# One projection instead of two for q and k: the rotary neighbour fetched by transfers within SBUF

**Trace summary.** One profiled execution on the slowest core, in us unless ns is written; L12 is line 12 of the kernel. 1 busy time (PEld: TensorE's weight loads), 2 busy tenths in 40 slices (PEclk: granted clock), 3 DMA queues, 4 the chain that ended last, 5 costly groups with the idle time before them and its releaser, 6 DMA issues.

```text
span 431.4 us, 10746 instructions
## 1 busy us (share of the span) xinstructions
PE 366.0 (85%) x3615; PEld 254.7 (59%) x3616; DVE 271.5 (63%) x726; ACT 169.4 (39%) x424; POOL 157.7 (37%) x217
## 2 busy tenths in 40 slices
PE   3687999999999999998798710399999999999992
PEld 1333545545444445444344410399999999999992
DVE  7576777885867868767463327166666666666650
ACT  1024536553555545544354510133333333333330
POOL 8343131334442435322213153024444444444332
PEclk9699999998999999999799965599999999999997
DMA  8143322214322230010101016202111111111200
GB/s 252 59 119 88 121 95 87 75 62 137 100 75 75 78 124 27 33 46 27 52 5 47 5 50 137 72 19 58 54 55 55 55 52 52 49 47 53 54 15 0
DMA packets 27846, 28.73 MB, mean 67 GB/s; under 512 B 6033, under 2 KB 21654, under 8 KB 27808
## 3 DMA queue, kind: packets, MB, share of 16 engines
q1 hardware_dynamic: 23872, 20.43, 15.9%
q0 software_dynamic: 2784, 6.32, 4.4%
q10 hardware_dynamic: 1152, 1.48, 1.2%
HBM read 16.26 MB, written 7.95 MB: 56 GB/s over the span
## 4 chain that ended last, share of the span: by engine, by line
PE 65%; DVE 11%; issue 6%; another core or an unknown queue 5%; ACT 4%; POOL 4%; DMA 4%; SPq 0%; POOLq 0%; DVEq 0%
PE ps_s L655 12%; PE ps_s L808 9%; PE ps_t L808 8%; PE ps_tt L819 8%; PE ps_o L819 8%; DVE nmax L951 7%; PE ps_o L703 4%; PE ps_a L624 3%; PE ps_t L674 3%; ACT ex L526 3%; PE ps_s L661 2%; PE ps_a L631 2%; DMA rows<-xr,rowi 2%; DMA xin<-in_x 2%
## 5 line engine op out<-in xcount | busy, mean ns | idle before, releaser
L526 ACT ACTIVATE ex<-ps_t 128x1024 f32<-128x1024 f32 x64 | 65.5, 1023 | 100.3 <-PE ps_t L686 84.3
L951 DVE TENSOR_REDUCE nmax<-ps_s 128x8 f32<-128x1024 f32 x62 | 75.8, 1223 | 39.8 <-PE ps_s L661 36.7
L655 PE MATMUL ps_s<-kblk,natq 32*128 32x512 f32 x248 | 71.8, 655 | 10.1 <-DVE nmax L951 6.3
L674 PE MATMUL ps_t<-qblk,natk 32*128 32x512 f32 x256 | 74.0, 655 | 1.7 <-ACT ex L526 1.2
L485 POOL DMA_INDIRECT out<-qblk x39 | 52.2, 1338 | 20.8 <-POOL gate L478 12.8
L1085 DVE COPY ex<-w 128x1032 f32 x39 | 27.2, 698 | 28.2 <-issue 27.8
L703 PE MATMUL ps_o<-ex,vaug 128*32 128x128 f32 x1024 | 42.0, 282 | 1.7 <-ACT oT L534 1.7
L808 PE MATMUL ps_s<-xn,ex 128*128 128x128 f32 x320 | 40.7, 282 | 0.0
L655 PEld LDWEIGHTS ps_s<-kblk,natq 32*128 32x128 f32 x248 | 19.0, 187 | 36.3 <-DVE nmax L951 25.6
L819 PE MATMUL ps_o<-w,kblk 128*128 x320 | 39.0, 275 | 0.0
L808 PEld LDWEIGHTS ps_s<-xn,ex 128*128 128x128 f32 x320 | 39.0, 199 | 0.0
(11 more groups left out here) (128 smaller groups left out, 582.4 us busy)
## 6 DMA issues: line engine op xcount, KB each, us to landing
qblk<-rows SPq DMA_DIRECT2D x39, 128.5 KB, 2.0
w<-in_L_ffn_W SPq DMA_DIRECT2D x8, 512.0 KB
cT<-in_ctxT SPq DMA_DIRECT2D x8, 256.0 KB, 2.7
xin<-in_x SPq DMA_DIRECT2D x8, 256.0 KB, 4.5
kblk<-natk SPq DMA_DIRECT2D x32, 64.0 KB
qblk<-natq SPq DMA_DIRECT2D x32, 64.0 KB, 2.0
nmr<-nmt SPq DMA_DIRECT2D x64, 4.0 KB
rows<-cols SPq DMA_DIRECT2D x5, 128.5 KB, 3.6
```

Of the source, the lines that this page charges most:

```text
L526: nc.scalar.activation(ex[:, r % EXB], ps_t[:].rearrange("p b (h l) -> p (b h) l", h=HQ), ACT.Exp, scale=SCALE).then_inc(exp_done, 1)
L655: mm(heads(s_bank(p), j), natq[g % 2][q, tok], kblk[g % 2][q, :, tok], start=True, stop=False, skip_group_check=True)
L674: mm(heads(ps_t, j), natk[g % 3][q, tok], qblk[g % 2][q, :, tok], start=True, stop=False, skip_group_check=True)
L951: nc.vector.tensor_reduce(nmax[m % 2][:, half * 2 * HQ:(half + 1) * 2 * HQ], bank[:].rearrange("p b (h l) -> p (b h) l", h=HQ), AX.X, ALU. ...
```

**Old kernel.**

| | before |
|---|---|
| median of 3 executions | 432.62 us (428.79 to 433.64) |
| profiled execution, its time | 433.24 us |
| profiled execution, its span | 431.4 us |
| TensorE matmul busy | 366.0 us, 85% |
| VectorE busy | 271.5 us, 63% |
| ScalarE busy | 169.4 us, 39% |
| POOL busy | 157.7 us, 37% |

**Task.**

```python
q = rotary(layernorm(x) @ Wq.T + bq)
k = rotary(ctx @ Wk.T + bk)
v = ctx @ Wv.T + bv
# rotary, per pair (a, b) of neighbouring features:
#   ra = a * cos - b * sin ;  rb = b * cos + a * sin
x = x + (softmax(causal(q k^T * 8**-0.5)) @ v) @ Wo.T + bo
x = x + two_experts_of_eight(layernorm(x))      # routed feed-forward, 512 hidden units
```

**Change tried.** For groups 1 to 7 the projections with the swapped weights are gone (group 0 keeps them). q or k is projected once into ps_a. VectorE makes the cosine product from it as before, and after that ScalarE copies it, with its bias, to raw in SBUF. Eight transfers on SyncE's queue fetch each partition's neighbour of the pair (partition k ^ 4 of each block of 8) from raw into swapped, POOL multiplies it by the sines, and POOL adds the halves. The key projection stands in round 0 instead of rounds 1 and 3, the query projection in round 5 instead of 5 and 7; q_blocks moves from round 1 to 2 and k_blocks from 5 to 6.

```diff
--- before.py
+++ after.py
@@ -75,6 +75,8 @@
         cT = [sb(f"cT{i}", [P, GT]) for i in range(2)]
         rot1 = sb("rot1", [P, GB, L])
         rot2 = sb("rot2", [P, GB, L])
+        raw = sb("raw", [P, GT])
+        swapped = sb("swapped", [P, GT])
         natk = [sb(f"natk{i}", [P, GT]) for i in range(3)]
         natq = [sb(f"natq{i}", [P, GT]) for i in range(2)]
         kblk = [sb(f"kblk{i}", [P, HQ, GT]) for i in range(2)]
@@ -174,6 +176,8 @@
         proj_ready = sem("proj_ready")
         cos_done = sem("cos_done")
         sin_done = sem("sin_done")
+        raw_in_sb = sem("raw_in_sb")
+        swap_in = sem("swap_in")
         k_rot = sem("k_rot")
         q_rot = sem("q_rot")
         kblk_in = [sem(f"kblk_in{i}") for i in range(2)]
@@ -326,6 +330,16 @@
                 for i in range(HQ):
                     sp.dma_start(qblk[g % 2][i::HQ, i, :], natq[g % 2][i::HQ, :]).then_inc(qblk_in[g % 2], 16)
 
+            def swap_rows(g, i, ways):
+
+                if 0 in ways:
+                    sp.wait_ge(raw_in_sb, 2 * (g - 1) + i + 1)
+                    if g >= 2 or i == 1:
+                        sp.wait_ge(sin_done, 2 * g + i)
+                for k in ways:
+                    to, of = k, k ^ HQ
+                    sp.dma_start(swapped[to::2 * HQ, :], raw[of::2 * HQ, :]).then_inc(swap_in, 16)
+
             def maxima_rows(m):
 
                 if m == 0:
@@ -346,9 +360,15 @@
             for r, n, t, g, h in all_rounds():
                 if t == 0 and batch(n + 1):
                     maxima_rows(n + 1)
-                if h == 1 and group(g + 1, 1):
+                if h == 2 and group(g + 1, 1):
                     q_blocks(g + 1)
-                if h == 5 and group(g + 2, 1):
+                if h == 2 and group(g + 2, 1):
+                    swap_rows(g + 2, 0, range(0, HQ))
+                if h == 3 and group(g + 2, 1):
+                    swap_rows(g + 2, 0, range(HQ, 2 * HQ))
+                if h == 7 and group(g + 2, 1):
+                    swap_rows(g + 2, 1, range(2 * HQ))
+                if h == 6 and group(g + 2, 1):
                     k_blocks(g + 2)
                 if h == 4 and group(g + 5, 4):
                     load_x(g + 5)
@@ -430,6 +450,7 @@
 
             def add_halves(g, i):
 
+                pool.wait_ge(cos_done, 2 * g + i + 1)
                 pool.wait_ge(sin_done, 2 * g + i + 1)
                 if i == 0 and g >= 3:
                     pool.wait_ge(st_ready, 16 * (g - 2))
@@ -441,6 +462,14 @@
                 nc.gpsimd.tensor_tensor(to[:], rot1[:].rearrange("p b l -> p (b l)"), rot2[:].rearrange("p b l -> p (b l)"),
                                         ALU.add).then_inc(done, 1)
 
+            def times_sin(g, i):
+
+                pool.wait_ge(swap_in, 128 * (2 * (g - 1) + i + 1))
+                pool.wait_ge((q_rot, k_rot)[i], g + i)
+                nc.gpsimd.tensor_tensor(rot2[:], swapped[:].rearrange("p (b l) -> p b l", b=GB),
+                                        sinT[:].rearrange("p (b l) -> p b l", b=1).to_broadcast((P, GB, L)),
+                                        ALU.mult).then_inc(sin_done, 1)
+
             def scatter(g, t):
 
                 pool.wait_ge(rowi_ready, g + 1)
@@ -457,8 +486,12 @@
             add_bo(0)
             for r, n, t, g, h in all_rounds():
                 if h == 0 and group(g + 1, 1):
+                    times_sin(g + 1, 1)
+                if h == 1 and group(g + 1, 1):
                     add_halves(g + 1, 1)
                 if h == 4 and group(g + 2, 1):
+                    times_sin(g + 2, 0)
+                if h == 5 and group(g + 2, 1):
                     add_halves(g + 2, 0)
                 if h == 1 and group(g + 2, 1):
                     rstd(g + 2)
@@ -503,6 +536,14 @@
 
                 act.wait_ge(xT_ready, g + 1)
                 nc.scalar.activation(xT[:], bank(g, "xT"), ACT.Copy).then_inc(xT_in_sb, 1)
+
+            def evac_raw(g, i):
+
+                act.wait_ge(proj_ready, 2 * (g + 1) + i + 1)
+                act.wait_ge(cos_done, 2 * g + i + 1)
+                if g >= 2 or i == 1:
+                    act.wait_ge(swap_in, 128 * (2 * (g - 1) + i))
+                nc.scalar.activation(raw[:], ps_a[:], ACT.Identity, bias=bcol[:, 2 * i:2 * i + 1]).then_inc(raw_in_sb, 1)
 
             def norm_x(g):
 
@@ -560,6 +601,8 @@
                     norm_route(g - 2, (2, 3))
                 if 0 <= r < PAIRS:
                     exp(r)
+                if h in (1, 6) and group(g + 2, 1):
+                    evac_raw(g + 2, h // 4)
                 if t == 1 and batch(n + 2):
                     evac_maxima(n + 2)
                 if h == 7 and group(g - 1):
@@ -602,7 +645,10 @@
 
                 pe.wait_ge(xn_ready, GB * (g + 1))
                 if g >= 1:
-                    pe.wait_ge(sin_done, 2 * g + 1)
+                    pe.wait_ge(cos_done, 2 * g + 1)
+                    pe.wait_ge(raw_in_sb, 2 * g - 1)
+                if g >= 4:
+                    pe.wait_ge(place_read, g - 3)
                 for t in range(GB):
                     i = tr(bank(g, "xT")[:, t * L:(t + 1) * L], xn[g % 2][:, t, :], ident[:])
                 i.then_inc(xT_ready, 1)
@@ -612,21 +658,16 @@
                 if i == 0:
                     pe.wait_ge(ctx_in[g % 2], 16 * (g // 2 + 1))
                     if g >= 1:
-                        pe.wait_ge(sin_done, 2 * g)
+                        pe.wait_ge(v_ready, g)
                 if i == 2:
                     pe.wait_ge(xT_in_sb, g + 1)
-                if i == 1 and g >= 1:
-                    pe.wait_ge(cos_done, 2 * g + 1)
-                    if g >= 4:
-                        pe.wait_ge(place_read, g - 3)
-                if i == 3 and g >= 1:
-                    pe.wait_ge(v_ready, g + 1)
                 mm(bank(g, KINDS[i]), (wk, wks, wq, wqs)[i][:], (cT[g % 2], cT[g % 2], xT, xT)[i][:], start=True, stop=True).then_inc(proj_ready, 1)
 
             def project_v(g):
 
                 if g >= 1:
                     pe.wait_ge(cos_done, 2 * g + 2)
+                    pe.wait_ge(raw_in_sb, 2 * g)
                 for t in range(GB):
                     i = mm(bank(g, "v")[:, t * L:(t + 1) * L], cT[g % 2][:, t * L:(t + 1) * L], wv[:], start=True, stop=True)
                 i.then_inc(vproj_ready, 1)
@@ -740,8 +781,9 @@
                 pe.wait_ge(oh_ready, g + 1)
                 if g + 4 < NG:
                     pe.wait_ge(cos_done, 2 * (g + 4) + 1)
+                    pe.wait_ge(raw_in_sb, 2 * (g + 4) - 1)
                 elif g + 4 == NG:
-                    pe.wait_ge(sin_done, 2 * NG)
+                    pe.wait_ge(v_ready, NG)
                 o = ps_a[:, 0:(GB + 1) * E_N].rearrange("p (t e) -> p t e", e=E_N)
                 if g >= 1:
                     pe.wait_ge(place_read, g)
@@ -785,12 +827,12 @@
                 if t == 0 and batch(n - 3):
                     project_o(n - 3)
                 if group(g + 2, 1):
-                    if h in (1, 3):
-                        project(g + 2, h // 2)
+                    if h == 0:
+                        project(g + 2, 0)
                     if h == 4:
                         x_transpose(g + 2)
-                    if h in (5, 7):
-                        project(g + 2, h // 2)
+                    if h == 5:
+                        project(g + 2, 2)
                     if h == 6:
                         project_v(g + 2)
                 if h == 2 and group(g - 2):
@@ -919,7 +961,7 @@
 
             def rotate(g, i, half):
 
-                dve.wait_ge(proj_ready, 4 * g + 2 * i + half + 1)
+                dve.wait_ge(proj_ready, 2 * i + half + 1 if g == 0 else 2 * (g + 1) + i + 1)
                 if half == 0 and i == 1:
                     dve.wait_ge(k_rot, g + 1)
                 if half == 0 and i == 0 and g >= 1:
@@ -1002,14 +1044,10 @@
                 p = r + AHEAD
                 if t == 1 and batch(n - 3):
                     residual(n - 3)
-                if h == 0 and group(g + 1, 1):
-                    rotate(g + 1, 1, 1)
-                if h == 2 and group(g + 2, 1):
+                if h == 1 and group(g + 2, 1):
                     rotate(g + 2, 0, 0)
                 if h == 3 and group(g - 2):
                     route_place(g - 2)
-                if h == 4 and group(g + 2, 1):
-                    rotate(g + 2, 0, 1)
                 if h == 6 and group(g + 2, 1):
                     rotate(g + 2, 1, 0)
                 if h == 7 and group(g + 2, 1):
```

**Outcome.** New time over old: 1.0951, so slower.

| | before | after |
|---|---|---|
| median | 433.22 us (428.79 to 438.31, 10 executions) | 473.38 us (470.75 to 474.65, 10 executions) |
| ratio | | 1.0951, 95% interval 1.0908 to 1.0993 |
| span of the profiled execution | 431.4 us | 473.7 us |
| mean granted clock of TensorE | 0.937 | 0.893 |
| first exp begins | 35.62 us | 43.65 us |

The kernel became 40 us slower. Some executions are slow, more than 1.5% above the fastest of their kernel and at a lower granted clock, and the ratios and their intervals leave these out. The last three rows are read from the starts of ScalarE's exp, one for each round. The 42.3 us between the two spans are 8.0 us of filling the pipe, 32.9 us of the six groups that still project for a later one, and 1.4 us behind them.

A forecast was written before the change was run, and what follows sets the result against it. The prediction took a 2.62 us round floor, set by the maxima and exp loops, with TensorE nearly always busy. From 432.6 us it took 6 us for six steady groups and added 2 us of fill: about 429 us, range 422 to 439.

The forecast's parts named there:

- The failed step: Steady groups: q's detour runs from about round 7 to the next group's round 3, some 12 us, and just fits.
- priced the detour at 9.9 us: Per projection: ACT copy 0.6, eight issues 4.8, landing 2.0, two POOL passes 2.5 us; POOL and ACT off the path.
- The way to slower: SyncE's queue passes the group's 26 to 27 us, stalls scores or norm_x; about 441 us; slower by over 1%: 0.28.
- the wrong ring: On SyncE's queue: q_blocks, k fetches, k_blocks, q fetches, 23.4 us, with the maxima rows queued between.
- The gain: Six steady groups at 1.0 us each: 6 us saved.
- rounds 3 and 7, which lose their projections: Attention stage: a removed projection returns at most 0.48 us, about 1.0 us a group for both rounds.
- 0.4 us for the moves: Round 0 takes the key projection, and project_v waits behind exp for q's copy: about 0.4 us cost, an estimate.
- 0.4 us from a rotation: VectorE loses a 0.68 us rotation from the chain around the routing rounds; 0.4 us of it counted as gain.
- The fill: Filling the pipe costs about 2 us more, as k's eight fetches must land before q is copied to raw.

**Why the prediction was wrong.**

The forecast was 429 us (422 to 439), most likely faster; the time is 473.38 us against 433.22 us, 9.5% slower.

**The main cause: a single rot1, held through the detour, and a cosine product that waits for it ahead of the row maxima.** The cosine product of k and of q both go to rot1, and POOL's sum frees it. Before, rot1 was held through the second projection, the sine product and the sum. After the change it is held through the copy, eight issues, the landing and two POOL passes, 15.5 and 17.0 us in one measured group, and the two follow one another, so that this group can't be shorter than 32.5 us. The six steady groups, those that still project for a later one, took 32.1 us each in the mean, where they had taken 26.6 us. VectorE waited 39.3 us for POOL's sums in the trace after. With rot1 given twice and every transfer kept, the time fell from 473.38 to 447.86 us, 25.5 us of the 40.2 us of loss. With the transfers taken out and rot1 single it fell to 431.42 us. With half of the transfers four executions took 438 to 453 us, and VectorE's waits for POOL's sums fell by 27.3 us, against 28.8 us of issues taken out. The Trainium skill, "PSUM — Partial Sum Buffer", Engine vs sequencer instructions, states that VectorE's queue is strictly first in, first out. The trace agrees: in one group, from 172.5 to 177.8 us VectorE did nothing, and the normalising and the maxima behind the rotation began only when it was through.

**The failed step: "for q it runs from about round 7 to round 3 of the next group, some 12 us, so it just fits".** The forecast priced the detour at 9.9 us and set it against the first use of natq, the scores in round 3. The real deadline was the next writer of the buffer that the detour holds, k's cosine product in round 1, two rounds earlier. For k the deadline was q's cosine product in round 6. The price was low too. From the start of the copy of q (164.43 us) to the end of its sum (177.73 us) it took 13.3 us, with k_blocks' 2.4 us of issues ahead of the fetches, and 3.2 us instead of 2.0 us between the end of the last issue and POOL's sine product. The Trainium skill, "DMA: Bandwidth & Descriptors", Anatomy of one DMA, puts the fixed part of a transfer that GpSimd issues at about 2.0 us. These transfers are issued by SyncE, and this trace shows 1.3 us and 3.2 us from the end of the last issue to the reader.

**The way to slower was seen, with the wrong ring and a price of 441 us.** It ran through SyncE's queue: q_blocks (the transfers of natq into qblk), k's fetches, k_blocks, q's fetches. The 112 transfers put idly into the kernel before, in the same order of the queue, gave 431.93 us, ratio 0.9998 (0.9962 to 1.0034), so the queue had room. With rot1 twice every wait of that ring was still there, and 25.5 us went all the same; in its six steady groups SyncE waited 3.0 us for POOL's sums and 23.1 us for the maxima, so it was not the detour that held the queue up. The ring that closed runs through rot1, and SyncE's issues are only a length in it: k's fetches began 6.05 us after k's copy, behind the maxima rows and q_blocks.

With rot1 twice, 14.7 us are left above the kernel before. The transfers still cost 15.0 us in the six steady groups there (166.8 us with them, 151.8 us without), and which of the detour's later readers costs it was not isolated. A second raw, in the kernel with two rot1, gave 445.65 us, which the intervals don't tell from 447.86 us.

**The gain came out near its size, in part by luck: 6 us forecast for the six steady groups, 7.7 us measured without transfers (151.8 against 159.4 us).** It was added up from rounds 3 and 7, which lose their projections, about 1.0 us a group, less 0.4 us for the moves, and 0.4 us from a rotation. Taken between the starts of the exps and summed over the six groups, the steps from rounds 3 and 7 to the next shrank by 2.4 and 0.8 us, those from rounds 1 and 2 by 2.9 us, and those from rounds 0, 5 and 6 grew by 8.5 us. The step from round 4 shrank by 10.1 us (28.0 to 17.9). There ScalarE's exp of round 5 had waited 13.6 us, four times 3.2 to 3.5 us, for something that the trace of the kernel before does not name, and without transfers it did not. With the idle transfers in the kernel before such a wait stood there once, 3.3 us, and the step was 22.4 us, with both rotations kept. So how much of the 7.7 us is the work saved stays open.

**The fill was mis-sized: 2 us forecast, 8.0 us measured, and mostly for another reason.** The forecast put it down to k's fetches standing ahead of q's copy. Without any transfer the first exp was still 6.7 us late, so 1.3 us are left for the fetches. The cause of most of the rest is TensorE's clock. The projection that was removed had broken up a gap; without it TensorE idled 2.55 us from 23.5 us on, and the granted clock, 1.00 until 26 us, was 0.50 from 28 to 40 us; from 20 to 44 us it was 0.64 (0.66 in the kernel with its transfers) instead of 1.00, with projections at 1.91 instead of 1.02 us, the lower of the two levels (1.2 and 2.4 GHz). With two projections put back whose results nobody reads, the first exp moved from 42.3 to 36.8 us and the time from 431.42 to 424.64 us, 1.8% below the kernel before (0.9823, 0.9773 to 0.9874). The Trainium skill, "TensorE: Matmul & The Clock Gate", Part 1, states that the clock has these two rates and that the engine's recent activity sets which; the runs agree. In the kernel after, the holes of the attention stage cost clock as well: 0.87 to 0.93 in three stretches of 32 us between 118 and 214 us, against 1.00 in three of 28 us between 111 and 195 us before.

**What to carry to other kernels.**

When a path between a buffer's writer and its reader gets longer, look for the next writer of that buffer and for what stands behind it in its engine's queue; that is the deadline, not the first use of the result. A detour of transfers wants one more copy of the buffer whose next writer waits for it: here a second rot1 returned 25.5 us, and a second raw nothing that the intervals show. To place the waiting instruction later in its in-order queue is another way; no run here tried it. Taking work from TensorE while a pipe fills can cost more than the work: check that the gap it leaves does not take the clock down.

**What was not expected of the hardware.**

- In the kernel without transfers, two projections more that nobody reads made it 6.8 us faster (424.64 against 431.42 us), as TensorE kept its higher clock through the fill (1.00 against 0.64 from 20 to 44 us).
- Sixteen more transfers a group of 32 KB within SBUF, 0.6 us of SyncE's issue time each, did not move the time when nobody waited for them (431.93 us against 433.2 us).
- While rot1 was single, VectorE's waits fell nearly one for one with the issues in the detour: four issues of 0.6 us less in each of twelve detours, 28.8 us, took 27.3 us off them.
